# Two adapter layers in pairs of tiles: layer 0's addition of the second tile at the pair's end, its low-rank products later, the fourth sum on VectorE, some residues on GpSimd

## The diff under test

In a pair, TensorE makes the next first tile's B product after the adapter products of a, and adds layer 0 to that tile behind part 0 of b; the next second tile's B product follows there, and its addition stands at the very end of the pair. The second tile's split and the sums move to the beginning of the next pair. The fourth sum is made on VectorE, into a buffer of its own, s4, instead of on GpSimd into xt. GpSimd waits for the gates of tile a before the residues of S1, S4 and A. The residues of t_w's second and third block, made before the pairs, move from VectorE to GpSimd.

```diff
+        _, s4 = over(("t_gap", [P, 6 * CB * HT], F32), ("s4", [P, CB, P], F32))
...
 # GpSimd, before the pairs
+            def t_chunk_lo(c):
+                for k in range(1, 3):
+                    pool.wait_ge(t_hi, 2 * c + k)
+                    nc.gpsimd.tensor_tensor(t_w[:, k, 1, c, 0:H], t_raw[:, k, 1, c, 0:H],
+                                            t_w[:, k, 0, c, 0:H].bitcast(F32), ALU.subtract).then_inc(t_lo, 1)
...
 # GpSimd, per pair
                 s_lo(q, S3, s3_slot(q), xt[:, 0, chunks(0), :])
                 s_lo(q, S2, s2_slot(q), xt[:, 1, chunks(1), :])
-                make_s4(q)
-                if a + 2 < T:
-                    pool.wait_ge(s4_made, q + 1)
-                    a_lo_paired(a + 2, a + 3, a + 3)
+                pool.wait_ge(gate_step, GATE * (a + 1))
                 s_lo(q, S1, s1_slot(q), xt[:, 1, chunks(0), :])
-                s_lo(q, S4, s4_slot(q), xt[:, 1, chunks(1), :])
+                s_lo(q, S4, s4_slot(q), s4[:, :, :])
...
-                if a + 4 < T:
-                    reload_b(a + 4)
-                    reload_b(a + 5)
-                    reload_a(a + 4)
                 if a + 2 < T:
...
-                    a_lo_paired(a + 3, min(a + 5, T - 1), min(a + 4, T - 1))
+                    a_lo_paired(a + 2, a + 3, a + 3)
+                    pool.wait_ge(bx_step, bx_count(a + 3))
+                    a_lo_paired(a + 3, a + 3, a + 3)
                 if a + 4 < T:
+                    reload_b(a + 4)
+                    reload_a(a + 4)
+                    reload_b(a + 5)
                     reload_a(a + 5)
...
 # TensorE, per pair
                 product(s3_slot(q), *t_block(2), PD, True)
-                if more:
-                    make_bx(a + 2)
...
                 product(s2_slot(q), *t_block(1), PB, False)
-                turn_gated(a, bx_count(a + 2) + 1 if more else bx_count(T))
+                turn_gated(a, bx_count(a + 2))
                 product(A2, *w_block(1, 0), PA, False)
                 pe.wait_ge(gt_ready, 2 * (a + 1))
                 pair_lora(a, 0, O[0])
                 pair_lora(a, 1, PA)
                 if more:
+                    make_bx(a + 2)
+                pair_first_part(q, 1)
+                if more:
+                    add_l0(a + 2)
                     make_bx(b + 2)
-                    add_l0(a + 2)
-                pair_first_part(q, 1)
...
                 product(B2, *w_block(0, 1), PB, False)
-                if more:
-                    add_l0(b + 2)
                 turn_gated(b, bx_count(b + 2) + 1 if more else bx_count(T))
...
                 pair_lora(a, 2, PC)
+                if more:
+                    add_l0(b + 2)
...
 # VectorE, per pair
+                else:
+                    sums_of_pair(q)
                 if more:
-                    turn_x(a + 2)
                     aT_part(a + 2)
-                    bT_part(a + 2)
                 choose_experts(a)
                 weigh_experts(a)
                 if more:
-                    bT_part(b + 2)
-                    bx_half_part(a + 2)
-                    bx_rest(a + 2)
+                    turn_x_half(a + 2, 0)
+                    bT_part(a + 2)
                 gated_t_part(a)
                 if more:
-                    turn_x(b + 2)
+                    turn_x_half(a + 2, 1)
+                    aT_part(b + 2)
+                    bx_half_part(a + 2)
+                    turn_x_half(b + 2, 0)
+                    bx_rest(a + 2)
+                    turn_x_half(b + 2, 1)
+                    bT_part(b + 2)
+                choose_experts(b)
+                if more:
+                    raw_lo(a + 2, 0)
+                weigh_experts(b)
+                if more:
+                    raw_lo(a + 2, 1)
                     bx_half_part(b + 2)
-                    raw_lo(a + 2, 0)
                     bx_rest(b + 2)
-                    raw_lo(a + 2, 1)
-                    aT_part(b + 2)
-                choose_experts(b)
-                weigh_experts(b)
                 gated_t_part(b)
-                if more:
-                    sums_of_pair(q + 1)
                 out_b1(q)
                 out_b2(q)
```

More of the change, by code:

```diff
@@ L515, in _ @@
                     pool.wait_ge(t_step, 10 * (m - 3))
+                if m >= 6:
+                    t_chunk_lo(m - 6)
+                    pool.wait_ge(t_lo, 2 * (m - 5))
             def s_lo(q, which, slot, raw):
@@ L520, in s_lo @@
                                         ALU.subtract).then_inc(ss_lo, 1)
[L522 to L526, removed]
             def a_lo_paired(m, last_b, last_a):
@@ L941, in x1_hi_half, with put_half @@
                 nc.scalar.copy(x1_at(m, h, 0), bank_chunks(X[m % 2][h])).then_inc(x1_hi_ready, 1)
+            def put_half(m, h):
+                j = m - K
+                act.wait_ge(turned_s, HB * j + h + 1)
+                if j == 0:
+                    act.wait_ge(x1_hi_ready, HB * (K - 1))
+                    act.wait_ge(x1_lo_ready, HB * (K - 1))
+                else:
+                    act.wait_ge(sh_ready, HB * j)
+                    act.wait_ge(sl_ready, HB * j)
+                    act.wait_ge(t_copied, 3 * (j // 2) + (2 if j % 2 == 1 else 0))
+                    act.wait_ge(s_step, 3 * (j // 2))
+                nc.scalar.copy(bank_chunks(SX[h]), xt[:, m % 2, chunks(h), :]).then_inc(x_put, 1)
             def put_part(m):
-                j = m - K
                 for h in range(HB):
[L946 to L955, removed]
+                    put_half(m, h)
             def raw_hi(m, h):
@@ L1008, in s4_hi @@
                 act.wait_ge(p_psum, 7 * q + P7)
-                nc.scalar.copy(xs[:, s4_slot(q), 0, :, :], xt[:, 1, chunks(1), :]).then_inc(ss_hi, 1)
+                nc.scalar.copy(xs[:, s4_slot(q), 0, :, :], s4[:, :, :]).then_inc(ss_hi, 1)
             def copy_ab(q):
@@ L1135, in _ @@
                     split_b(K + 1)
-                if K - CB <= n < K:
-                    t_split(n - (K - CB))
+                if 3 <= n < 3 + CB:
+                    t_split(n - 3)
                 out_part(n, 2)
-            s3_hi(0)
-            s2_hi(0)
             for q in range(PAIRS):
@@ L1144, in _ @@
                 more = b + 2 < T
+                if q > 0:
+                    split_b(b)
+                s3_hi(q)
+                s2_hi(q)
                 if q == 0:
-                    act.wait_ge(o_psum, NP * K)
                     for c in range(CB):
                         t_last_split(c)
-                if more:
-                    put_part(a + 2)
-                    a_hi_part(a + 2)
                 exp_part(a)
@@ L1154, in _ @@
                 s1_hi(q)
+                if more:
+                    a_hi_part(a + 2)
                 copy_s7(q)
@@ L1159, in _ @@
                         t1_hi(c)
-                if more:
-                    swap_part(a + 2, a + 3)
-                    pair_part(a + 2)
                 copy_bc(q)
@@ L1166, in _ @@
                 if more:
-                    swap_part(b + 2, b + 3)
[L1168 to L1172, removed]
+                    swap_part(a + 2, a + 3)
+                    put_half(a + 2, 0)
+                    pair_part(a + 2)
+                    a_hi_part(b + 2)
+                    put_half(a + 2, 1)
+                exp_part(b)
+                if more:
+                    raw_hi(a + 2, 0)
+                    keep_raw(a + 2, 0)
+                    swap_part(b + 2, b + 3)
+                    raw_hi(a + 2, 1)
                 copy_cd(q)
                 if more:
-                    split_b(b + 2)
-                    s3_hi(q + 1)
-                    s2_hi(q + 1)
+                    keep_raw(a + 2, 1)
+                    pair_part(b + 2)
+                    put_part(b + 2)
                 pair_out(b, 0, O[0], LB0, z_out)
@@ L1220, in turn_x_half @@
                 if q >= 0:
[L1221 to L1224, removed]
+                    dve.wait_ge(s4_made, q + 1)
+                    if j % 2 == 1 or h == 0:
+                        used = (S3, None, S1, S2)[2 * (j % 2) + h]
                         dve.wait_ge(ss_hi, 4 * q + used)
                         dve.wait_ge(ss_lo, 4 * q + used)
-                    dve.wait_ge(s_step, 3 * (q + 1))
                 src = x_in(m).rearrange("p g (j k) -> p k g j", k=C)
@@ L1256, in make_s, with make_s4 @@
                 nc.vector.tensor_tensor(dst, src, other, op).then_inc(s_step, 1)
+            def make_s4(q):
+                dve.wait_ge(s_step, 3 * q + 3)
+                if q > 0:
+                    dve.wait_ge(ss_lo, 4 * q)
+                nc.vector.tensor_tensor(s4[:, :, :], xt[:, 0, chunks(1), :], xt[:, 1, chunks(1), :],
+                                        ALU.subtract).then_inc(s4_made, 1)
             def sums_of_pair(q):
@@ L1263, in sums_of_pair @@
                 make_s(q, 3)
+                make_s4(q)
                 raw_lo(b, 1)
@@ L1279, in out_b2 @@
```

## The program it belongs to

```
# layer 0
Bx  = einsum('bni,bri->bnr', x, B0[adapter_ids])
x   = x + einsum('bnr,bor->bno', Bx, A0[adapter_ids])
# layer 1
base    = einsum('btd,od->bto', x, W)
logits  = einsum('btd,ed->bte', x, Wr) + 5.0 * one_hot(language_ids)
weights = softmax(top 2 of logits);  gates = weights at those 2 experts, else 0
h       = einsum('btd,erd->bter', x, A1)
x = x + base + 2.0 * einsum('bter,bte,eor->bto', h, gates, B1)
```

## Baseline

| | us |
|---|---|
| median of three runs | 607.76 (602.59 to 610.08) |
| profiled execution, its own time | 612.9 |
| span of the profiled execution | 611.1 |
| TensorE (PE) busy | 542.6 (89%) |
| VectorE (DVE) busy | 436.6 (71%) |
| ScalarE (ACT) busy | 273.9 (45%) |
| GpSimd (POOL) busy | 286.4 (47%) |

### Profiler output for the unedited kernel

One profiled execution on the slowest core, in us unless ns is written; L12 is line 12 of the kernel. 1 busy time (PEld: TensorE's weight loads), 2 busy tenths in 40 slices (PEclk: granted clock), 3 DMA queues, 4 the chain that ended last, 5 costly groups with the idle time before them and its releaser, 6 DMA issues.

```text
span 611.1 us, 9805 instructions
## 1 busy us (share of the span) xinstructions
PE 542.6 (89%) x3356; PEld 479.2 (78%) x3356; DVE 436.6 (71%) x904; ACT 273.9 (45%) x617; POOL 286.4 (47%) x263
## 2 busy tenths in 40 slices
PE   6899999988977889988788897979889798897997
PEld 5699998977866768777677786869778687786886
DVE  5889666778596886958688696776858668586712
ACT  4554433343455445454544544445453444445421
POOL 5341379895546552615555252552615536242320
PEclk9799999997997999999999997998979989798999
DMA  8834334430423231324223242332333313330021
GB/s 341 237 103 123 113 112 113 113 113 31 126 69 86 83 107 55 121 86 139 77 66 115 55 139 86 105 95 60 105 86 125 96 39 113 79 103 1 2 92 47
DMA packets 31158, 60.45 MB, mean 99 GB/s; under 512 B 4348, under 2 KB 20476, under 8 KB 31108
## 3 DMA queue, kind: packets, MB, share of 16 engines
q1 hardware_dynamic: 24432, 38.81, 19.9%
q0 software_dynamic: 6656, 20.98, 12.2%
q10 hardware_dynamic: 20, 0.03, 0.0%
HBM read 43.02 MB, written 16.78 MB: 98 GB/s over the span
## 4 chain that ended last, share of the span: by engine, by line
PE 42%; DVE 32%; issue 11%; ACT 7%; POOL 5%; DMA 1%; DVEq 1%; POOLq 0%; ACTq 0%
PE o_bank L728 14%; PE o_bank L691 8%; PE x_bank L737 8%; DVE a_raw L1306 5%; PE x_bank L610 5%; DVE weight L1376 4%; DVE xt L1229 3%; DVE xt L1256 3%; ACT bx_pair L934 3%; DVE gate L1380 2%; DVE gate L1383 2%; POOL xs L519 2%; POOL xt L525 2%; PE o_bank L680 2%; DVE b_raw L1298 2%
## 5 line engine op out<-in xcount | busy, mean ns | idle before, releaser
L728 PE MATMUL o_bank<-w_hi,xs 128*128 128x512 f32 x384 | 134.8, 424 | 5.5 <-ACT out_sb L1039 5.3
L536 POOL TENSOR_TENSOR a_t<-a_raw,a_t 64x1024 fp32r<-64x1024 f32 x22 | 52.6, 2389 | 180.2 <-ACT a_t L907 164.0
L728 PEld LDWEIGHTS o_bank<-w_hi,xs 128*128 128x128 f32 x384 | 78.6, 205 | 26.4 <-ACT out_sb L1039 8.7
L691 PE MATMUL o_bank<-w_hi,xs 128*128 128x324 f32 (+1 forms) x336 | 93.5, 352 | 0.0
L728 PE MATMUL o_bank<-w_lo,xs 128*128 128x512 f32 x192 | 80.1, 417 | 0.0
L519 POOL TENSOR_TENSOR xs<-xt,xs 128x512 fp32r<-128x512 f32 x48 | 61.7, 1297 | 38.1 <-ACT xs L991 25.0
L399 POOL DMA_INDIRECT a_in<-in_L_cond_A_dram,a_run x64 | 60.9, 952 | 19.0 <-issue 16.2
L691 PEld LDWEIGHTS o_bank<-w_hi,xs 128*128 128x128 f32 x336 | 62.2, 196 | 5.5 <-issue 1.0
L1306 DVE STREAM_TRANSPOSE a_raw<-a_in 128x1024 f32<-128x1024 f32 x32 | 64.1, 2005 | 3.0 <-DMA a_in<-in_L_cond_A_dram,a_run 3.0
L1184 DVE TENSOR_TENSOR xs<-x_bank,xs 128x512 fp32r<-128x512 f32 x64 | 43.1, 684 | 27.9 <-ACT xt L973 27.4
L1229 DVE STREAM_TRANSPOSE xt<-x_near 128x512 f32<-128x512 f32 x48 | 54.4, 1154 | 9.3 <-POOL xt L525 9.3
(11 more groups left out here) (154 smaller groups left out, 1123.3 us busy)
## 6 DMA issues: line engine op xcount, KB each, us to landing
out_dram<-out_sb SPq DMA_DIRECT2D x30, 512.0 KB, 3.2
x_near<-in_x_dram SPq DMA_DIRECT2D x104, 128.0 KB, 3.1
w_in<-in_L_cond_W_dram SPq DMA_DIRECT2D x6, 512.0 KB, 8.4
x_far<-in_x_dram SPq DMA_DIRECT2D x16, 128.0 KB, 3.7
x_near<-in_x_dram SPq DMA_DIRECT2D x2, 512.0 KB, 7.9
out_sb<-in_L_cond_W_dram SPq DMA_DIRECT2D x2, 512.0 KB, 15.9
a_in<-in_L_cond_A_dram,a_run POOLq DMA_INDIRECT x64, 3.5
out_dram<-out_sb SPq DMA_DIRECT2D x4, 162.0 KB, 2.5
```

The costliest lines, as they stand in the source:

```text
L536: nc.gpsimd.tensor_tensor(lower, a_raw[Q:P, m % 2, :], lower.bitcast(F32), ALU.subtract)\
L691: mm = pe.matmul(O[part][:, 0:hi - lo], x1_at(n, c // CB, low)[:, c % CB, :], w[:, c, lo:hi], start=(k == 0), stop=(k == K3 - 1), skip_gro ...
L728: mm = pe.matmul(O[0][:, 0:hi - lo], xs[:, raw_slot(j, c // CB), low, c % CB, :], w[:, c, lo:hi], start=(k == 0), stop=(k == K3 - 1), skip ...
```

## A guess before measuring

The prediction took TensorE to bound the pairs; up to 6.9 us a pair recoverable, less 2.6 us for a new late chain, left 4.3 us; with 11 pairs, 607.8 - 47 = 561 us, range 546 to 588.

## Measured

The kernel now needs 9.3% less time.

The changed kernel takes 550.64 us (median of 4 runs, 548.11 to 553.03) against 608.92 us (602.59 to 612.16) beside it: a ratio of 0.907, 95% interval 0.899 to 0.916. It is faster by 58.3 us. The profiled execution of the kernel before was one of its longer ones, so the spans differ a little more, 611.1 against 548.9 us, 62.2 us.

What follows compares the result with a forecast made beforehand.

Steps and rivals of the forecast that it cites:

- TensorE bounds the pairs: Pairs of tiles from 150 us on: TensorE, busy for 33.9 us of 37.5 us, was taken to set their length.
- the lost clock: In the pairs: a mean granted clock of 0.91 was priced at about 3.4 us a pair.
- the clock's fall follows the waits: In the pairs: the clock below full speed, about 3.4 us a pair, was taken to follow TensorE's waits.
- Four waits: TensorE's waits for gated tile's transposition, its residue, second tile's turned rows, first output part's leaving: 38.3 us, 3.5 a pair.
- 6.9 us were forecast to be recoverable: In each pair: with all four waits on the path, up to 6.9 us could return.
- VectorE stands still beside GpSimd: At the gates: the weight product takes 1.94 us while GpSimd makes its residue, 0.16 us otherwise, so the gate is late.
- A new late chain: Second tile's low-rank steps, behind its gates and two residues, ahead of its gated residue: 1 us waiting plus clock, 2.6 us.
- The residues moved to GpSimd before the pairs are hidden: Before the pairs: the few residues moved to GpSimd should be hidden; no cost was given.
- 11 x 4.3 = 47 us: Over 11 pairs: 4.3 us gained in each, taking 607.8 us to 561 us.

## Looking back

### Why the prediction came out right, and where its steps missed

**The main cause.** A pair of the kernel before was a loop through four engines: the second tile's addition, the pair's sums and their residues, the turned rows, A's transposition, the gates, the low-rank steps, the gated residue, the next turned rows, the second tile's own low-rank steps, transposition of A and residue of A, and the addition again. At full clock that took 36.0 us, with 31.2 us of TensorE's busy time in it. The change takes no product away; it takes the loop apart, so that TensorE finds nearly each input ready: 31.76 us a pair, 1.2 us of it idle. In the chain of work that ended last, TensorE's share of the span rose from 42% to 63%, and VectorE's fell from 32% to 14%. That TensorE's own pace did not set the time before is shown by the kernel before with products added in three of its waits: at full clock, with those waits filled, a pair still took 35.95 us. At least two parts are needed together. With GpSimd kept quiet during the gates alone, in the old order, the kernel took 602.3 us against 603.8 us before. With the new order but GpSimd at work on A beside the gates (and ScalarE rounding A ahead of the exponential, some 0.7 us of the 4.5 us by which the gates grew) it took 589.3 us, and with only the second tile's addition back at its old place 586.7 us, against 550.6 us for the whole change. Each of the two undoings loses over 60% of the gain, so they cannot be added up. The other parts (the fourth sum on VectorE, the later B products, the residues made before the pairs) were not undone alone, and what each is worth is not shown.

**TensorE bounds the pairs, and the lost clock comes on top, 3.4 us a pair: missed.** TensorE was busy for most of a pair, but the loop set its length. Products put into three of its waits brought the granted clock, as a mean over a pair, from 0.91 to 1.00 of 2.4 GHz, and the time stayed, 605.2 us against 607.2 us, because the second tile's addition then waited 1.3 us for GpSimd's residue of A. Half clock cost 37.5 - 36.0 = 1.5 us in the pairs that had it, six of ten, and not 3.4 us. The rate of the clock was read off the window rightly, but it was priced as if nothing else ended last. That the clock's fall follows the waits, as the forecast took it, was half right: filled waits brought the clock back, but a pair with 5.2 us of waits kept it and one with 4.1 us lost it.

**Four waits, 3.5 us a pair (for the gated tile's turning, its residue, the second tile's turned rows, the leaving of the first output part): right as far as it went.** All four went or moved to b's gates. But a fifth, 1.2 us for the residue of A before the second tile's addition, stood only in the first pair and the four full-clock pairs; the forecast's list left it out (6.6 us in five times). This and the clock offset each other: 6.9 us were forecast to be recoverable, and 36.89 - 30.55 = 6.3 us a pair stood above TensorE's busy time after.

**VectorE stands still beside GpSimd: right, but freeing it did not pay by itself.** The product that makes the gates' weights took 1.94 us beside GpSimd and 0.16 us after the change, and VectorE's busy time in a pair fell from 27.7 (27.0 in a half-clock pair) to 23.4 us. With only this put right, in the old order, the time stayed (602.3 against 603.8 us).

The Trainium skill, "GPSIMD Engine Reference", section 1, says that GpSimd shares its SBUF interfaces with VectorE, with contention for instructions that have two SBUF inputs or use a 2-port mode. The traces agree: a product of two 128x1 SBUF tiles was held to 1.9 us, while a step with one input in PSUM (xt from x_bank and xt) took 0.69 us at 390.67 us of the trace before, beside a GpSimd residue that ran from 390.30 us for 1.29 us, and 0.68 us with GpSimd idle at 390.08 us.

**A new late chain costs 2.6 us a pair (1 us of waiting, 1.6 us of clock): right in kind, too dear.** b's gated residue now comes behind two residues and the low-rank steps on VectorE, as forecast, and TensorE waits 0.9 + 0.3 = 1.2 us a pair for it and for the gated tile. The clock loss of 1.6 us did not come: the clock read 1.00 from the first pair to the end.

**The residues moved to GpSimd before the pairs are hidden: nothing speaks against it, but the first pair was overlooked.** It fell from 42.5 to 31.05 us, 11.4 us. Before, VectorE spent 2.27 us on the last two of these residues and 2.80 us on four more of the weights before it turned the next rows. Before, the first pair was 6.5 us longer than the full-clock pairs behind it (42.46 against 35.97 us). In the two kernels that keep the move and undo another part, the added GpSimd work beside the gates or the addition's old place, it was not: 34.6 and 34.7 us, against 34.4 to 36.2 us for the others. How much of the 11.4 us is due to the move was not run apart.

**The sum.** Forecast: 11 x 4.3 = 47 us, 561 us. Measured: 5.1 us in each of ten pairs and 11.4 us in the first, 62.2 us by the profiles and 58.3 us by the medians, so 550.6 us, inside the range of 546 to 588 us. The range held partly because the dear chain and the missed first pair erred toward too little gain while the clock erred toward too much; that part of the hit is luck.

### What to carry to other kernels

An engine that is 90% busy may still not set the time. Where its clock falls, fill its waits with products that nobody reads and see whether the time moves, before the clock is priced. Where a loop runs through several engines, removing one wait can move it to the next member, as it did here when only the gates were freed; here the full gain came only with slack for the other members too. Place GpSimd's work away from the short serial steps of VectorE (0.16 us became 1.94 us for one of them here), and check what it collides with next.

### What the runs showed of the hardware

The kernel before, in one execution, had four pairs at full clock up to 355 us (5.2 us of waits in one of them) and six with a stretch at 1.2 GHz from there on (4.1 us of waits in one of them, granted clock 0.91 over a pair). With the second tile's addition alone at its old place, one wait of 2.9 us a pair, the clock fell for a stretch (0.95 and 0.91 over a pair); with 2.4 us of that wait filled by products it read 1.00. In the changed kernel, with waits of 0.3 and 0.9 us a pair, it did not fall.

The Trainium skill, "TensorE: Matmul & The Clock Gate", part 1, says that the clock is throttled by default and that recent activity releases it. The two runs with added products agree: over a pair the clock rose from 0.91 to 1.00 in the old order, and from 0.91 or 0.95 to 1.00 with the addition put back; only the second, in which TensorE's work set the pair's length but for one wait, also gained time, 586.7 to 567.8 us.
